# Mixture-of-experts tokens binned by pair of experts instead of by expert, with final rows scattered to the output

### What does this kernel compute?

```python
x = x + attention(layernorm(x), ctx_1024, mask)          # called x1 below
xt = layernorm(x).reshape(-1, d)
g = gelu(xt @ wg1 + bg1)                                   # d 128 -> 32
probs = softmax(g @ wg2)                                   # 8 experts
top_vals, top_idx = top_k(probs, 2)
gates = zeros_like(probs).at[arange(n)[:, None], top_idx].set(top_vals)
h = gelu(einsum('nd,edh->enh', xt, w_in))
o = einsum('enh,ehd->end', h, w_out)
y = einsum('ne,end->nd', gates, o)
return x + y
```

### What does the change do?

The 28 unordered pairs of experts are the bins now. A token has one place in `routed_rows`, so it is scattered once, and its row carries x1, the eight gates and its own number beside the normalised values (265 words for 138). There is one part only: all blocks come after the last group's routing and one table. A block is 128 rows and both experts of its pair; there are 91, whatever the tokens are, of which those without rows read padding. SP loads for each block the rows and two first-layer weights into rings of eight (before: rows and one weight, rings of six). VectorE takes the transposed rows out of PSUM (before: ScalarE), multiplies both experts' results by their gates and adds x1. GpSimd scatters the 128 final rows to the output, leaving out rows whose number lies beyond N. The buffers and passes that joined the two experts' rows go away. Padding of the 28 regions' ends is written by SP and by ScalarE's queue.

```diff
-PARTS = 2
-SPS = (13, 3)
-BT = 2
-BLK = BT * P
-NBS = tuple((KTOP * n + E * (BLK - 1)) // BLK for n in TPS)
-GB = 3
-RX = 2 * GB
-RY = 20
+PAIRS = [(a, b) for a in range(E) for b in range(a + 1, E)]
+NP = len(PAIRS)
+BLK = P
+REG = N + BLK
+NB = (N + NP * (BLK - 1)) // BLK
+RR = 4
+GB = 4
+RX = 8
+RH = 3
+RY = 6
...
                 def load_group(g):
...
+                    first, n = GROUPS[g]
                     _, values = nc.values_load_multi_w_load_instructions(
+                        row_table[0:1, first:first + n], engines=[mybir.EngineType.SP], min_val=0, max_val=ROWS - BLK,
...
+                    _, experts = nc.values_load_multi_w_load_instructions(
+                        expert_table[0:1, first:first + n, :].rearrange("p b c -> p (b c)"),
...
+                    if g == 0:
+                        sp.wait_ge(s_pad, 16 * (NP + 1))
+                        for i in range(RR):
+                            sp.wait_ge(s_scat[i], 16 * U * (NS // RR))
                     for k in range(n):
                         b = first + k
...
                         if b >= RX:
                             sp.wait_ge(s_bt, b - RX + 1)
-                            sp.wait_ge(s_gm, b - RX + 1)
-                            sp.wait_ge(s_tok, min(b - RX + 1, NBS[0]))
-                        sp.dma_start(xb[:, r, :, :], rows_d[bass.ds(at, BLK), :].rearrange("(p u) w -> p u w", u=BT)
-                                     ).then_inc(s_xb[r], 16)
-                        if b >= RX:
-                            sp.wait_ge(s_up, b - RX + 1)
-                        sp.dma_start(wi[:, r, :], w_in[bass.ds(expert, 1), :, :].rearrange("e d h -> d (e h)")
-                                     ).then_inc(s_wi[r], 16)
+                            sp.wait_ge(s_yb, b - RX + 1)
+                        sp.dma_start(xb[:, b % RX, :], rows_d[bass.ds(values[k], BLK), :]).then_inc(s_xb[b % RX], 16)
+                        for j in range(2):
+                            sp.dma_start(wi[:, b % RX, j, :],
+                                         w_in[bass.ds(experts[2 * k + j], 1), :, :].rearrange("e d h -> d (e h)")
+                                         ).then_inc(s_wi[b % RX], 16)
...
-                    for c in range(2):
-                        last = nc.tensor.matmul(UBK[b % 2][:, c * BLK:(c + 1) * BLK],
-                                                wi[:, b % RX, c * P:(c + 1) * P],
-                                                xbT[:, b % RH, :], start=True, stop=True)
+                    for j in range(2):
+                        for c in range(2):
+                            last = nc.tensor.matmul(UBK[b % 2][:, (2 * j + c) * BLK:(2 * j + c + 1) * BLK],
+                                                    wi[:, b % RX, j, c * P:(c + 1) * P], xbT[:, b % RH, :],
+                                                    start=True, stop=True)
...
                 def gated(b):
...
+                    nc.vector.scalar_tensor_tensor(out=part[:, b % 2, :], in0=DBK[b % 2][:, 0:D], scalar=gate[:, b % RH, 0:1],
+                                                   in1=xb[:, b % RX, X1:X1 + D], op0=ALU.mult, op1=ALU.add
+                                                   ).then_inc(s_part, 1)
+                    dve.wait_ge(s_part, b + 1)
+                    nc.vector.scalar_tensor_tensor(out=yb[:, b % RY, :], in0=DBK[b % 2][:, D:2 * D],
+                                                   scalar=gate[:, b % RH, 1:2], in1=part[:, b % 2, :],
+                                                   op0=ALU.mult, op1=ALU.add).then_inc(s_yb, 1)
...
+                for r in (NS - 2, NS - 1):
                     take_logits(r)
                     gate_probs(r)
                     find_two_largest(r)
                     dve.wait_ge(s_ch, r * CH + 9)
                     select(r)
...
+                    count_tokens(r)
...
+                    positions(r)
+                make_tables()
...
+                def scatter_out(b):
                     pool.wait_ge(s_tok, b + 1)
                     pool.wait_ge(s_yb, b + 1)
...
+                    nc.gpsimd.indirect_dma_start(
+                        out=out, out_offset=bass.IndirectOffsetOnAxis(ap=token_row[:, b % RY:b % RY + 1], axis=0),
+                        in_=yb[:, b % RY, :], in_offset=None, bounds_check=N - 1, oob_is_err=False
+                        ).then_inc(s_ysc[b % RY], 16)
```

More of the change, by code:

```diff
@@ L34 @@
 KTOP = 2
-PARTS = 2
-SPS = (13, 3)
-FIRST = (0, 13)
-TPS = tuple(n * U * P for n in SPS)
-BT = 2
-BLK = BT * P
-REGS = tuple(n + BLK for n in TPS)
-NBS = tuple((KTOP * n + E * (BLK - 1)) // BLK for n in TPS)
[L43 to L52, removed]
+PAIRS = [(a, b) for a in range(E) for b in range(a + 1, E)]
[3 more added lines that the diff above has]
+NB = (N + NP * (BLK - 1)) // BLK
+assert NB <= P
+IDLE_AT = NP * REG
+ROWS = IDLE_AT + BLK
+X1, GATE, TOK = D, 2 * D, 2 * D + E
+RW = 2 * D + E + 1
+ROUND = float(1 << 23)
 CH = 9
+CNT = 4
 RING = 5
-GB = 3
-GROUPS = [(p, b, min(GB, OB[p] + NBS[p] - b)) for p in range(PARTS) for b in range(OB[p], OB[p] + NBS[p], GB)]
-RX = 2 * GB
+RR = 4
+GB = 4
+GROUPS = [(b, min(GB, NB - b)) for b in range(0, NB, GB)]
+RX = 8
 RH = 3
-RY = 20
[L60 to L78, removed]
+RY = 6
+SHIFTS = (1, 2, 4, 8, 16)
+LEAD = SHIFTS[-1]
 def position_encodings():
@@ L109, in build @@
[L109 to L113, removed]
+    first_of, second_of = (np.array([q[i] for q in PAIRS], np.float32) for i in range(2))
+    tile_no, row_no = np.arange(NT)[None, :], np.arange(P)[:, None]
@@ new lines, in build @@
+    fields = {
+        "region": np.arange(NP) * REG,
+        "experts": np.arange(E),
+        "bits": 2 ** np.arange(E),
+        "codes": 2 ** first_of + 2 ** second_of,
+        "to_next": np.concatenate([np.diff(first_of, append=0.0), np.diff(second_of, append=1.0)]),
+        "base": np.stack([BLK * np.arange(P), np.zeros(P), np.ones(P)], axis=1),
+        "row": row_no,
+        "token": tile_no * P + row_no,
+    }
+    fields = {k: np.broadcast_to(np.asarray(v, np.float32), (P, np.shape(v)[-1])) for k, v in fields.items()}
@@ new lines, in build @@
+    ends = np.cumsum([v.shape[1] for v in fields.values()])
+    place = {k: slice(int(e) - v.shape[1], int(e)) for (k, v), e in zip(fields.items(), ends)}
+    NR = int(ends[-1])
+    routing_c = nc.inline_tensor(np.ascontiguousarray(np.concatenate(list(fields.values()), axis=1)), name="routing")
+    region_c = nc.inline_tensor(np.ascontiguousarray(fields["region"]), name="region_starts")
+    next_c = nc.inline_tensor(np.ascontiguousarray(fields["to_next"]), name="expert_steps")
+    padding = np.zeros((BLK, RW), np.float32)
@@ L148, in build @@
         tri_s, ones16 = sb("tri_s", [P, P], F16), sb("ones16", [P, P], F16)
[L149 to L152, removed]
+        run_s, routing = sb("run_s", [P, NP]), sb("routing_s", [P, NR])
+        region_s, experts_s, bits, codes, base, row_no, token_rows = (
+            routing[:, place[k]] for k in ("region", "experts", "bits", "codes", "base", "row", "token"))
         x_all = sb("x_all", [P, NT, D])
@@ L179, in build @@
         var2, rstd2, shift2 = sb("var2", [P, U]), sb("rstd2", [P, U]), sb("shift2", [P, U])
-        rows = sb("rows", [P, 3, U, RW])
+        rows = sb("rows", [P, RR, U, RW])
         xt2 = sb("xt2", [P, U * P])
@@ L222, in build @@
[L222 to L233, removed]
@@ L234, in build @@
-        xbT = sb("xbT", [P, RH, BLK])
[L235 to L243, removed]
+        NW, NW2, NW3 = 6, 7, 5 + 2 * U
@@ new lines, in build @@
+        count, blocks_f = sb("count", [P, NP]), sb("blocks_f", [P, 2, NP])
+        cum = sb("cum", [P, 2, LEAD + NP])
+        tails = sb("tails", [P, NP], U32)
+        past = sb("past", [P, NP])
+        to_next, moved = sb("to_next", [P, 3, NP]), sb("moved", [P, 3, NP])
+        of_block = sb("of_block", [P, 3])
+        spread_out = sb("spread_out", [P, 3, P])
+        row_table, expert_table = sb("row_table", [P, P], U32), sb("expert_table", [P, P, 2], U32)
+        expert_oh = sb("expert_oh", [P, NB, 2, E])
@@ new lines, in build @@
+        wi, wo = sb("wi", [P, RX, 2, HID]), sb("wo", [P, E, 2, D])
+        xb = sb("xb", [P, RX, RW])
+        xbT = sb("xbT", [P, RH, BLK])
+        hb = sb("hb", [P, RH, 4, BLK])
+        gtmp, gate = sb("gtmp", [P, 2, E]), sb("gate", [P, RH, 2])
+        part = sb("part", [P, 2, D])
+        yb = sb("yb", [P, RY, D])
+        token_row = sb("token_row", [P, RY], U32)
+        s_tab, s_spread, s_tabp, s_tabd, s_wo, s_cum, s_tails, s_pad = (sem(n) for n in (
+            "table_chain", "table_spread", "table_in_psum", "tables_ready", "w_out_loaded", "cum_zeroed",
+            "tails_ready", "padding_stored"))
@@ L244, in build @@
         s_xb = [sem(f"rows_loaded{i}") for i in range(RX)]
         s_wi = [sem(f"w_in_loaded{i}") for i in range(RX)]
[L246 to L251, removed]
+        s_ysc = [sem(f"out_rows_scattered{i}") for i in range(RY)]
```

(143 more changed lines are left out.)

447 lines of the change are left out of this document (123 added, 324 removed).

### What does the profiler show before the change?

How to read it: one execution, slowest core, us unless ns; L and a number is a source line. 1 busy time by engine, 2 the same in 40 slices (tenths; PEclk the granted TensorE clock), 3 DMA queues, 4 the chain that set the end, 5 groups by cost and what they waited for, 6 DMA issues and landing times.

```text
span 762.3 us, 17286 instructions
## 1 busy us (share of the span) xinstructions
PE 567.0 (74%) x6054; PEld 386.6 (51%) x6054; DVE 463.8 (61%) x1511; ACT 352.8 (46%) x606; POOL 358.7 (47%) x438
## 2 busy tenths in 40 slices
PE   3588988988898898889888676362777868779800
PEld 1245654545554554555454365362666757668700
DVE  4478998887977887797868753252223223223374
ACT  2255876866666685666756343221222222224300
POOL 4122236474455546445633356565555565550075
PEclk9999999999999999999989769596898897889955
DMA  3363122122212212211110343242644443445498
GB/s 90 71 201 82 44 59 74 28 68 64 61 32 58 68 35 61 62 34 29 33 42 9 83 131 100 68 130 76 170 117 128 128 128 109 122 118 170 137 365 288
DMA packets 74470, 73.80 MB, mean 97 GB/s; under 512 B 22032, under 2 KB 61840, under 8 KB 74096
## 3 DMA queue, kind: packets, MB, share of 16 engines
q1 hardware_dynamic: 64160, 53.86, 26.5%
q0 software_dynamic: 8640, 18.37, 6.8%
q10 hardware_dynamic: 1584, 0.46, 0.2%
HBM read 44.99 MB, written 27.70 MB: 95 GB/s over the span
## 4 chain that ended last, share of the span: by engine, by line
PE 56%; issue 19%; DVE 11%; SPq 7%; POOL 4%; DMA 2%; ACT 1%; another core or an unknown queue 1%; ACTq 0%; POOLq 0%; DVEq 0%
PE probs_t L633 12%; PE bank L644 10%; PE probs_t L477 6%; PE scores L463 6%; SPq L281 4%; PE bank L495 4%; DVE smax L863 3%; PE bank L490 3%; POOL sm L1381 3%; PE scores L467 3%; DVE sm L867 3%; PE scores L624 3%; PE bank L504 2%; PE bank L443 2%; PE bank L534 2%
## 5 line engine op out<-in xcount | busy, mean ns | idle before, releaser
L1318 POOL DMA_INDIRECT routed_rows<-rows,pos x128 | 126.1, 985 | 136.6 <-DVE pos L963 94.1
L633 PE MATMUL probs_t<-xbT,wi 128*128 128x256 f32 x312 | 100.2, 450 | 76.1 <-issue 76.1
L1354 POOL DMA_INDIRECT expert_rows_by_token<-yb,token_row x118 | 113.0, 957 | 90.9 <-DVE token_row L1212 46.3
L1218 DVE TENSOR_TENSOR yb<-bank,gate 128x256 f32<-128x256 f32 x78 | 33.1, 425 | 182.2 <-PE bank L644 94.1
L810 ACT ACTIVATE hb<-probs_t 128x512 f32<-128x512 f32 x78 | 46.6, 597 | 163.5 <-PE probs_t L633 95.2
L633 PEld LDWEIGHTS probs_t<-xbT,wi 128*128 128x128 f32 x312 | 61.8, 220 | 89.2 <-issue 80.8
L863 DVE TENSOR_REDUCE smax<-scores 128x16 f32<-128x1024 f32 x64 | 78.0, 1219 | 40.7 <-PE scores L467 36.8
L771 ACT ACTIVATE pt<-probs_t 128x1024 f32<-128x1024 f32 x64 | 65.5, 1023 | 79.6 <-PE probs_t L477 76.4
L644 PE MATMUL bank<-wo,hb 128*128 x624 | 93.0, 298 | 0.0
L463 PE MATMUL scores<-kx,qT 64*64 64x512 f32 x512 | 73.9, 644 | 20.0 <-DMA kx<-kT 10.7
L644 PEld LDWEIGHTS bank<-wo,hb 128*128 128x128 f32 x624 | 86.7, 215 | 0.1
(11 more groups left out here) (131 smaller groups left out, 874.5 us busy)
## 6 DMA issues: line engine op xcount, KB each, us to landing
xb<-routed_rows SPq DMA_DIRECT2D x78, 138.0 KB
wi<-w_in SPq DMA_DIRECT2D x78, 128.0 KB
kx<-expert_rows_by_token SPq DMA_DIRECT2D x26, 256.0 KB
ctx_in<-ctx_t SPq DMA_DIRECT2D x16, 256.0 KB
x_all<-x SPq DMA_DIRECT2D x16, 256.0 KB
kx<-kT SPq DMA_DIRECT2D x256, 16.0 KB
out<-x_all SPq DMA_DIRECT2D x16, 256.0 KB
expert_rows<-yb SPq DMA_DIRECT2D x19, 128.0 KB, 2.0
```

Of the source, the lines that this page charges most:

```text
L633: last = nc.tensor.matmul(UBK[b % 2][:, c * BLK:(c + 1) * BLK], wi[:, b % RX, c * P:(c + 1) * P], xbT[:, b % RH, :], start=True, stop=True)
L1318: nc.gpsimd.indirect_dma_start(out=rows_d, out_offset=bass.IndirectOffsetOnAxis(ap=pos[:, buf, k, u:u + 1], axis=0), in_=rows[:, buf, u, : ...
L1354: nc.gpsimd.indirect_dma_start(out=tok_d, out_offset=bass.IndirectOffsetOnAxis(ap=token_row[:, b % RY, u:u + 1], axis=0), in_=yb[:, b % RY ...
```

### What were the times without the change?

| | |
|---|---|
| median of three runs | 757.35 us |
| the profiled execution's own time | 764.19 us |
| its span in the profile | 762.3 us |
| mean granted TensorE clock | 0.891 |
| busy TensorE, VectorE, ScalarE, GpSimd | 567.0, 463.8, 352.8, 358.7 us |
| moved by the DMA engines | 73.80 MB |

### What happened to the run time?

The edit saved 16.9% of the run time.

The kernel after takes 630.01 us (median of four runs, 627.14 to 637.38) against 757.99 us for the kernel before (median of four), a ratio of 0.8311 with a 95% interval of 0.8253 to 0.8368. The profiled span fell from 762.3 to 625.3 us, by 137.0. The profiled execution of the kernel before took 764.19 us, 6 us above its median, so part of these 137.0 us is that execution's.

What follows compares the result with a forecast made beforehand. Attention, bound by TensorE and VectorE in turn, stays; what follows about 450 us decides. Span 762 - 41 - 28 + 38 + 10 + 4 = 745, some 5 us less unprofiled: 740 us, 8 in 10 between 690 and 792.

Steps and rivals of the forecast that it cites:

- Attention was forecast as unchanged: Attention stage: bound by TensorE and VectorE in turn, hardly changes although each token tile is scattered once, not twice.
- The block pace: Expert block loop: 91 blocks at 2.7 us with one scatter each, 246 us against 242 us before.
- The pace without scatters, 2.2 us: Old blocks without scatters, read from 68 up-matmul records in 38 us; if it holds throughout, near 695 us in all.
- SP's issue: Block loop: SP's loads start 0.52 us apart, twelve per four blocks need 6.2 us, register loads on top; supports 2.7 us.
- The mechanism given for a slower outcome: Block loop: three loads of about 390 KB plus the scatter hold 3.33 us a block, about 797 us; slower had chance 0.29.
- The routing of the last two groups: Between attention and blocks: routing, counting, tabling, padding and scattering now exposed, adding 38 us with TensorE nearly idle.
- The tail behind the last down matmul: Kernel end: about 41 us of loading, adding and storing expert rows go; the last block's scatter adds some 6 us.
- The 4 us put down for the wider routing: Routing instructions: the wider routing adds some 4 us to the span.
- TensorE's two stalls of 14.66 and 13.43 us: Old block loop: both stalls, 28 us together, were to go.

### Why was the prediction wrong?

**Main cause.** The kernel became 17% faster mainly because GpSimd issues fewer indirect scatters while the other engines work: one per token tile instead of two in attention, one per block instead of two in the expert blocks. A second scatter close behind the first held up TensorE and what waits for it, although GpSimd itself was not the limit. With the second scatters of the rows put back into the new kernel at the old places, attention ended at 447.1 us instead of 392.5 (447.5 in the old kernel). With a second scatter of each block's result put back, a block took 3.52 us instead of 2.00, where GpSimd needs 2.56 us for two, and the span rose from 625.3 to 763.9 us. With one of two scatters a block taken from the old kernel, its blocks took 200.6 us instead of 270.5. The other 18 us down to the new kernel's 182.4 are not split by a run; stalls of 20 us in all were left there, at the old kernel's runs of eight row scatters.

The forecast was 740 us, with a span of 745 us; the kernel took 630.01 us, with a span of 625.3. Of the 120 us between, attention has 55.0 and the blocks 63.6.

**Attention was forecast as unchanged; it became 55.0 us shorter.** This step failed: the argument was that TensorE and VectorE bind that stage in turn, and so the scatters that go away were put at nothing, without a price from the trace. The scatters do slow TensorE: with the second ones put back, in a run of four, sixteen small matmuls took 1.55 us instead of 0.83, and a gelu behind them waited 3.99 us instead of 0.57. Only with the fewer scatters is VectorE nearly full in attention, 75.75 of 80 us against 65.60.

**The block pace was forecast as 2.7 us, the middle between 3.33 with two scatters and 2.2 without; it was 2.00.** This term was mis-sized: 246 us (91 times 2.7) where 182.4 were measured. The forecast rightly took the scatter as what set the two old paces apart, but nothing supported the middle. With one scatter every 2 us and a pause of about 0.9 us between them TensorE was 98% busy, and in the old kernel with one scatter a block the up matmuls of successive blocks started 2.11 us apart, as in its last blocks, which have no scatter. Two scatters 0.3 us apart cost 1.5 us a block. The pace without scatters, 2.2 us, was read too high as well, so even a forecast by it, near 695 us, would have been too slow, mainly by attention's 55.0 us.

**SP's issue was put forward for 2.7 us as well.** At 0.52 us each, three loads a block come to about 1.6 us of SP, less than the 2.00 us of a block, and the up matmuls waited for weights for 4.0 us in the whole kernel. The mechanism given for a slower outcome, three loads of 390 KB a block holding the loop at 3.33 us, did not come about either: the core moved 231 GB/s there, and with the rings for rows and weights cut from eight buffers to six the span was 624.1 us against 625.3.

**The routing of the last two groups, no longer hidden behind blocks, was forecast at 38 us and took 38.5**, from the last reciprocal of attention to the first up matmul. The old kernel hid all but 2.6 us of this, so the change paid 35.9 us here. **The tail behind the last down matmul went from 41.7 to 11.9 us**, near the forecast of some 6 us. The 4 us put down for the wider routing were not measured by themselves; attention, where most of it runs, became shorter. **TensorE's two stalls of 14.66 and 13.43 us in the old block loop went**, as forecast, but were only subtracted, not explained. Their timeline has GpSimd issuing scatters without a pause through most of the first, twelve in 14.9 us, which pointed to what the runs then showed.

**What the second scatter costs.** In the blocks it is not the bytes: with a second scatter of each block's result that wrote nearly nothing the span was 761.6 us, with one that wrote 64 KB a block 763.9. The issuer mattered in these runs: in the old kernel the blocks whose results SP stored came every 2.11 us, those with two GpSimd scatters every 3.33. The Trainium skill, "Trainium Kernel Development and Optimization", Key Constraints, states that transfers issued from SP, ScalarE and GpSimd run on the same 16 DMA engines, and that issuing from several engines at once only saves issue time; taken alone, this gives no reason for that difference. The engines that were late are TensorE and ScalarE: in the first stall of the old block loop a gelu of ScalarE that waits for TensorE alone started 14.4 us after the modelled end of its matmuls. The Trainium skill, "SBUF — State Buffer", two separate sides, states that on the engines' side only the port pair shared by VectorE and GpSimd causes contention, and that TensorE and ScalarE never wait on anyone. By that rule contention at those ports does not explain the gelu's wait.

**What stays open.** Which part of a scatter holds the others up, GpSimd's work or the passage of its packets, and whether TensorE's instructions or the signals of their end are late, cannot be told from these traces: matmul ends are modelled, and many of the waits carry no releaser that is shown. For attention, where the second scatters were put back with their bytes, it is not shown that the bytes do not count. A second scatter issued with forced pauses was not tried.

### What carries over to other kernels?

Look in the timeline for runs of GpSimd's indirect transfers and read what TensorE and its readers do inside and just behind them; waits with no shown releaser beside such a run are a likely cost of it, whatever GpSimd's busy share. Halve the number of such transfers, or place them one at a time with a pause, before tuning rings or loads; here that outweighed 13 more blocks, more than twice the weight loads and 36 us of exposed routing. Where two stretches of one trace differ in one thing that runs beside them, an experiment on that thing is worth more than a mean of the two.

### What did the runs show of the hardware that was not expected?

- The cost of a scatter depends on where it stands: four more scatters in each of 13 groups cost 24.2 us when all stood in pairs over four steps, and 54.6 us with four in a row first (0.47 and 1.05 us for each added scatter).
- A scatter whose rows are nearly all beyond its bound takes GpSimd as long (984 ns against 985), makes as many packets (8896 in the queue in both kernels) and holds the loop up as much as one that writes all rows (3.47 and 3.52 us a block).
- TensorE's granted clock followed: 1.00 in a window of the blocks of the kernel after, the 2.4 GHz level throughout, where TensorE was busy for 39.11 of 40 us; 0.88 in the same window with two scatters a block, a mean of both levels, where it was busy for 25.58. The modelled busy time of all up matmuls rose from 99.1 to 120.5 us and that of the down matmuls from 96.6 to 109.7, so part of the second scatter's cost is the clock.
